# Scaling and splitting the late weights on GpSimd, router products padded to 128, and new step tables in an eight-core audio tower

## What was changed

The four steps `split_rows`, `vo_first`, `split_weights` and `split_mixture` go from VectorE's table to GpSimd's, with the same arithmetic; only the one-column factor of the biases stays on VectorE, inside `weight_scales`. The router's first layer computes 128 output rows where 32 are used, and its second layer multiplies all 128 rows, the other 96 of which are zero. The tables of all five engines are laid out anew: among other things VectorE takes up `centre1@1`, `signs@2` and `parts1@1` (and TensorE `xq@2` and `xt1@1`) before the weights' peaks, and the `warm` products go from 411 to 300. The diff is cut to the start of the tables and the functions; the bodies that GpSimd gains are those that VectorE loses.

```diff
 PE_STEPS = """
-warm@0.30 fold_heads@0.0 warm@0.5 xq@0 warm@0.16 spread_bn@0 conv@0 fold_heads@0.1 xq@1 warm@0.10 conv@1 warm@0.9
-turn_head_peaks@0 warm@0.18 xt1@0 spread_heads@0 turn_wo@0 warm@0.5 z@0.0 warm@0.10 max@0.0 fold_model@0 z@0.1 z@0.2
-warm@0.41 turn_weight_peaks@0 z@0.3 warm@0.3 max@0.1 spread_weights@0 warm@0.22 max@0.2 warm@0.43 max@0.3 warm@0.31
-max@0.4 shift@0.0 warm@0.20 max@0.5 warm@0.5 scores@0.0 max@0.6 scores@0.1 ctx@0.0 scores@0.2 ctx@0.1 max@0.7
...
+warm@0.30 fold_heads@0.0 warm@0.3 xq@0 warm@0.14 spread_bn@0 conv@0 fold_heads@0.1 xq@1 warm@0.10 conv@1 warm@0.9
+turn_head_peaks@0 warm@0.24 xt1@0 spread_heads@0 turn_wo@0 warm@0.3 z@0.0 warm@0.6 max@0.0 z@0.1 xq@2 max@0.1 z@0.2
+z@0.3 xt1@1 max@0.2 fold_model@0 warm@0.5 max@0.3 warm@0.41 turn_weight_peaks@0 warm@0.10 max@0.4 shift@0.0
+spread_weights@0 warm@0.5 max@0.5 warm@0.5 scores@0.0 max@0.6 scores@0.1 ctx@0.0 max@0.7 scores@0.2 ctx@0.1 max@0.8
...
-rh@3 e1@3.0 warm@0.8 rl@3 e1@3.1 e2@3.0 e1@3.2 e2@3.1 e2@3.2 warm@0.13 o@3.0 o@3.1 o@3.2 o@3.3
+warm@0.13 o@3.0 o@3.1 o@3.2 o@3.3
 """
 DVE_STEPS = """
-heads_first@0.0 heads_first@0.1 kernel_signs@0 signs@0 signs@1 conv@0 moments1@0 centre1@0 heads_peak@0 parts1@0
-heads_tops@0 conv@1 heads_split@0.0 heads_split@0.1 wo_turned@0 moments1@1 weight_peaks@0 max@0.0 weight_tops@0
-vo_first@0 max@0.1 weight_scales@0 max@0.2 split_rows@0 max@0.3 shift@0.0 centre1@1 max@0.4 split_mixture@0 max@0.5
-split_weights@0 max@0.6 signs@2 max@0.7 shift@0.1 causal_scales@0 max@0.8 signs@3 max@0.9 parts1@1 max@0.10 max@0.11
...
+heads_first@0.0 heads_first@0.1 signs@0 kernel_signs@0 signs@1 conv@0 moments1@0 centre1@0 heads_peak@0 parts1@0
+heads_tops@0 conv@1 moments1@1 heads_split@0.0 heads_split@0.1 centre1@1 signs@2 max@0.0 wo_turned@0 parts1@1
+max@0.1 signs@3 max@0.2 weight_peaks@0 max@0.3 shift@0.0 weight_tops@0 max@0.4 weight_scales@0 max@0.5
+causal_scales@0 max@0.6 max@0.7 shift@0.1 max@0.8 max@0.9 max@0.10 max@0.11 shift@0.2 max@0.12 max@0.13 max@0.14
+max@0.15 shift@0.3 max@1.0 max@1.1 max@1.2 max@1.3 shift@1.0 max@1.4 max@1.5 max@1.6 max@1.7 shift@1.1 sums@0
...
 """
 POOL_STEPS = """
-consts@0 root1@0 z_low@0.0 root1@1 z_low@0.1 z_low@0.2 z_low@0.3 z_low@1.0 z_low@1.1 z_low@1.2 z_low@1.3 vo@0.0
-vo@0.1 vo@0.2 vo@0.3 root2@0 root1@2 y@0.0 z_low@2.0 z_low@2.1 z_low@2.2 y@0.1 y@0.2 y@0.3 z_low@2.3 root3@0 vo@1.0
...
+consts@0 root1@0 vo_first@0 root1@1 z_low@0.0 z_low@0.1 z_low@0.2 z_low@0.3 split_rows@0 split_mixture@0
+split_weights@0 z_low@1.0 z_low@1.1 z_low@1.2 z_low@1.3 vo@0.0 vo@0.1 vo@0.2 vo@0.3 root1@2 root2@0 z_low@2.0
+z_low@2.1 z_low@2.2 y@0.0 y@0.1 y@0.2 y@0.3 z_low@2.3 root3@0 vo@1.0 vo@1.1 vo@1.2 vo@1.3 root2@1 root1@3 z_low@3.0
...
 """
 SP_STEPS = """
-rows@0 shift@0.0 shift@0.1 sums@0.0 shift@0.2 sums@0.1 shift@0.3 sums@0.2 shift@1.0 sums@0.3 shift@1.1 sums@1.0
...
+shift@0.0 rows@0 shift@0.1 sums@0.0 shift@0.2 sums@0.1 shift@0.3 sums@0.2 shift@1.0 sums@0.3 shift@1.1 shift@1.2
...
 """
         h3 = [sb(f"h3_{i}", [P, NB, D]) for i in range(2)]
 
 
-        r_hid = sb("r_hid", [RH, 512])
+        r_hid = sb("r_hid", [P, 512])
+        rw2_rows = sb("rw2_rows", [P, E1])
         r_max, r_sum, r_inv, r_top, r_top2, r_second, r_gap, r_e2, r_den, r_w1, r_w2 = (
             sb(n, [P, NB]) for n in ("r_max", "r_sum", "r_inv", "r_top", "r_top2", "r_second",
                                      "r_gap", "r_e2", "r_den", "r_w1", "r_w2"))
                 g.memset(sum_rows[0][:], 0.0)
                 g.memset(sum_rows[1][:], 0.0).then_inc(sum_rows_cleared, 1)
                 g.memset(vo_blocks[:], 0.0).then_inc(vo_spread, 1)
+                g.memset(r_hid[:], 0.0)
+                link(g.memset(rw2_rows[:], 0.0))
                 link(g.memset(causal[:], 1.0))
 
                 link(g.affine_select(out=causal[:], in_=causal[:], compare_op=ALU.is_ge, fill=0.0, base=0,
                 link(g.iota(rank_i[:], pattern=[[-1, E0]], base=E0, channel_multiplier=0))
                 g.memset(ones_rows[:], 1.0)
                 g.memset(bias_rows[:], 0.0).then_inc(consts_made, 1)
+
+            def split_rows(b, k):
+
+                pool.wait_ge(scales_made.sem, scales_made.at(0))
+                pool.wait_ge(weights_in, 16 * 5)
+                pool.wait_ge(consts_made, 2)
+                biases = row_in[:, 0:8]
+                link(g.tensor_scalar(biases, biases, row_factor[:, 0:1], None, ALU.mult))
+                link(g.tensor_copy(row_part[:, 0, :], biases))
+                link(g.tensor_tensor(row_rest[:, 0, :], biases, row_part[:, 0, :], ALU.subtract))
+                link(g.tensor_copy(row_part[:, 1, :], row_rest[:, 0, :]))
+                link(g.tensor_tensor(row_rest[:, 1, :], row_rest[:, 0, :], row_part[:, 1, :], ALU.subtract))
+                g.tensor_copy(row_part[:, 2, :], row_rest[:, 1, :]).then_inc(rows_split, 1)
+
+            def vo_first_off(b, k):
+
+                pool.wait_ge(weights_in, 16 * 5)
+                link(g.tensor_tensor(vo_w, vo_w, vo_first, ALU.subtract))
+                pool.wait_ge(vo_spread, 1)
+                for s in range(2):
+                    half = slice(s * D, (s + 1) * D)
+                    last = g.tensor_scalar(vo_blocks[half, :, s, :], vo_w[half], 1.0 / XS, None, ALU.mult)
+                link(last)
+
+            def split_weights(b, k):
+                pool.wait_ge(scales_made.sem, scales_made.at(0))
+                for s, (lo, hi) in enumerate(SEGMENTS):
+                    link(g.tensor_scalar(w_nrm[:, lo:hi], w_raw[:, lo:hi], rsigma[:, H0 + s:H0 + s + 1], WS, ALU.mult, ALU.mult))
+                link(g.tensor_copy(w_hi[:], w_nrm[:]))
+                link(g.tensor_tensor(w_lo[:], w_nrm[:], w_hi[:], ALU.subtract))
+                for c in range(2):
+                    g.tensor_copy(z_w[:, 0, c, :], w_hi[:, W_Z:W_V])
+                    g.tensor_copy(z_w[:, 1, c, :], w_lo[:, W_Z:W_V])
+                g.tensor_copy(hid_scale[:], unscale[:, SG_HID:SG_HID + 1])
+                g.tensor_scalar(rb1_c, rb1_c, rescale[0:RH, SG_R:SG_R + 1], None, ALU.mult)
+                g.tensor_scalar(rw2_rows[0:RH], rw2_w, unscale[0:RH, SG_R:SG_R + 1], None, ALU.mult)
+                g.tensor_scalar(eb1_c, eb1_c, rescale[:, SG_E:SG_E + 1], None, ALU.mult)
+                g.tensor_scalar(e2_w, e2_w, unscale[:, SG_E:SG_E + 1], None, ALU.mult).then_inc(ready, 1)
+
+            def split_mixture(b, k):
+                link(g.tensor_scalar(mix_w, mix_w, rsigma[:, SG_MIX:SG_MIX + 1], WS, ALU.mult, ALU.mult))
+                link(g.tensor_copy(mix_parts[0][:], mix_w))
+                g.tensor_tensor(mix_parts[1][:], mix_w, mix_parts[0][:], ALU.subtract).then_inc(mixture_split, 1)
 
             def inverse_root(which):
 
                     pool.wait_ge(stored[b % 2].sem, stored[b % 2].at(b // 2 - 1, 1))
                 tree(po_out, o_tmp[k % 2], E1, h3[b % 2][:, k], out_sb[b % 2][:, k], out_ready.sem(b, k))
 
-            steps = {"consts": more_consts, "z_low": head_low, "vo": add_heads,
+            steps = {"consts": more_consts, "split_rows": split_rows, "vo_first": vo_first_off,
+                     "split_weights": split_weights, "split_mixture": split_mixture, "z_low": head_low, "vo": add_heads,
                      "y": add_mixture, "o": add_out, **{f"root{i}": inverse_root(i) for i in (1, 2, 3, 4)}}
             for what, b, k in steps_of(POOL_STEPS):
                 steps[what](b, k)
                 if b >= 1:
 
                     act.wait_ge(router_logits.sem, router_logits.at(b - 1))
-                a.activation(r_hid[:], bank("rh", b)[0:RH, :], ACT.Relu,
+                a.activation(r_hid[0:RH, :], bank("rh", b)[0:RH, :], ACT.Relu,
                              bias=rb1_c).then_inc(router_hidden_in.sem, 1)
 
             def exp_router(b, k):
...
                 setup(v.reciprocal(hid_down[:], hid_bound[:]))
                 setup(v.tensor_scalar(hid_down[:], hid_down[:], HS, None, ALU.mult))
 
-                v.scalar_tensor_tensor(out=y_up[:], in0=hid_down[:], scalar=WS, in1=rsigma[:, SG_MIX:SG_MIX + 1],
-                                       op0=ALU.mult, op1=ALU.mult)
+                setup(v.scalar_tensor_tensor(out=y_up[:], in0=hid_down[:], scalar=WS, in1=rsigma[:, SG_MIX:SG_MIX + 1],
+                                             op0=ALU.mult, op1=ALU.mult))
                 setup(v.scalar_tensor_tensor(out=y_down[:], in0=hid_bound[:], scalar=1.0 / (HS * WS),
                                              in1=sigma[:, SG_MIX:SG_MIX + 1], op0=ALU.mult, op1=ALU.mult))
+
+                n = R_ALL // 8
+                setup(v.scalar_tensor_tensor(out=row_factor[:], in0=row_in[:, 8:9], scalar=y_up[0:n, 0:1], in1=row_in[:, 9:10],
+                                             op0=ALU.mult, op1=ALU.add))
 
                 setup(v.tensor_scalar(unscale[:], sigma[:], 1.0 / LIN, None, ALU.mult))
                 v.tensor_scalar(rescale[:], rsigma[:], LIN, None, ALU.mult).then_inc(scales_made.sem, 1)
```

(91 more changed lines are left out.)

83 lines of the change are left out of this document (10 added, 73 removed).

## The computation

```python
# per token of x [32, 512, 128] -> h [32, 510, 64]; the eight cores take 4 sequences each
h = batchnorm(conv1d(sign(x), sign(kernel)) + bias)            # 3 taps, 128 -> 64
n = layernorm(h)                                                # 8 heads, softmax over 510 keys
h = h + sum_h softmax((n Q_h^T)(n K_h^T)^T / 8) n VO_h
n = layernorm(h)
H = gelu_exact(n @ W1 + b1)                                     # 64 -> 256
p = softmax(H @ Wg + bg); e = argmax(p)                         # 8 experts, the top one
h = h + p[e] * (H @ Wd[e] + bd[e])
n = layernorm(h); L = (n Wq^T)(n Wk^T)^T; L = where(causal, L, 0)
h = h + (relu(L) / max(row, 1)) @ (n Wv^T) @ Wo^T
n = layernorm(h)
r = softmax(relu(n @ router_w1 + rb1) @ router_w2 + rb2)        # 64 -> 32 -> 6, top 2
w = softmax(top2(r))
h = h + sum_{e in top2} w_e * (relu(relu(n W1_e + b1_e) W2_e + b2_e) W3_e + b3_e)
```

## The kernel as it stood

| what | number |
|---|---|
| median of three runs | 321.35 us |
| the profiled execution: time, span of its slowest core | 319.51 us, 318.0 us |
| spans of the eight cores | 315.1 to 318.0 us |
| granted TensorE clock of the cores, share of full | 0.981 to 0.993 |
| TensorE (PE) busy | 291.7 us, 92% |
| VectorE (DVE) busy | 231.1 us, 73% |
| ScalarE (ACT) busy | 163.1 us, 51% |
| GpSimd (POOL) busy | 117.7 us, 37% |
| `warm` products | 411 |
| VectorE, from the start of `vo_first` to the next maximum | 29.27 to 31.23 us |
| VectorE, split of the biases up to the next maximum | 36.01 to 37.17 us |
| VectorE, split of the mixture up to the next maximum | 40.17 to 42.85 us |
| VectorE, split of the weights up to the next maximum | 43.98 to 48.43 us |
| router products, second layer: weight load and product of one | 187 ns, 249 ns, 32 of each, shape 32 rows x 128, 6 columns |

### Profiler output for the unedited kernel

One profiled execution on the slowest core, in us unless ns is written; L12 is line 12 of the kernel. 1 busy time (PEld: TensorE's weight loads), 2 busy tenths in 40 slices (PEclk: granted clock), 3 DMA queues, 4 the chain that ended last, 5 costly groups with the idle time before them and its releaser, 6 DMA issues.

```text
span 318.0 us, 5937 instructions; the slowest of 8 cores (315.1 to 318.0 us)
## 1 busy us (share of the span) xinstructions
PE 291.7 (92%) x2116; PEld 144.1 (45%) x2116; DVE 231.1 (73%) x598; ACT 163.1 (51%) x279; POOL 117.7 (37%) x236
## 2 busy tenths in 40 slices
PE   6988778889999989989999999999999999899993
PEld 6976622222253232235225335323536474576753
DVE  3479999666576953598997578978764888985755
ACT  1123035777645879344668833676941661324360
POOL 5706000021136106647201458710056546344443
PEclk9999979999999999999999999999999999999999
DMA  7600000000000000000000000000000000000000
GB/s 174 212 0 3 0 3 1 2 2 1 1 3 1 3 1 4 0 1 2 1 4 0 2 1 3 1 0 3 1 3 2 0 2 17 3 0 18 0 20 16
DMA packets 5813, 4.05 MB, mean 13 GB/s; under 512 B 3128, under 2 KB 5496, under 8 KB 5656
## 3 DMA queue, kind: packets, MB, share of 16 engines
q1 hardware_dynamic: 5656, 3.48, 4.3%
q10 hardware_dynamic: 128, 0.20, 0.3%
HBM read 3.05 MB, written 0.52 MB: 11 GB/s over the span
## 4 chain that ended last, share of the span: by engine, by line
PE 62%; DVE 21%; issue 6%; ACT 6%; POOL 2%; DMA 1%; POOLq 0%; DVEq 0%; ACTq 0%
PE g_bank L1282 22%; PE c_bank L1448 16%; PE s_bank L1432 13%; PE m_bank L1282 4%; DVE neg_max L1076 4%; ACT probs L770 2%; PE s_bank L1304 2%; DVE o_tmp L1243 1%; DMA attn_in<-attn_pack 1%; PE s_bank L1282 1%; DVE ln_stats L1012 1%; DVE part_sum L1110 1%; ACT hid L791 1%; ACT L770 1%; PE g_bank L1371 1%
## 5 line engine op out<-in xcount | busy, mean ns | idle before, releaser
L770 ACT ACTIVATE probs<-s_bank,exp_scale 128x512 f32<-128x512 f32 x128 | 81.1, 683 | 61.3 <-PE s_bank L1432 60.8
L1076 DVE TENSOR_REDUCE neg_max<-m_bank 128x2 f32<-128x1020 f32 x64 | 78.0, 1219 | 27.1 <-PE m_bank L1282 26.4
L1448 PE MATMUL c_bank<-probs,xn 128*64 128x512 f32 (+1 forms) x256 | 68.7, 621 | 0.5 <-ACT context L780 0.5
L1432 PE MATMUL s_bank<-z_all,xt 64*128 64x512 f16 x384 | 53.2, 383 | 4.1 <-ACT probs L770 2.3
L660 POOL TENSOR_TENSOR z_all<-z_whole,z_all 128x512 f16<-128x512 f32 x16 | 18.4, 1157 | 67.8 <-ACT z_whole L745 65.6
L650 POOL TENSOR_TENSOR ln_r<-ln_var,minus_half 128x4 f32<-128x4 f32 x16 | 17.0, 1060 | 68.3 <-DVE ln_var L1017 68.3
L1304 PE MATMUL s_bank<-idb 128*128 128x128 bf16 x411 | 32.2, 239 | 1.6 <-POOL idb L610 1.6
L1304 PEld LDWEIGHTS s_bank<-idb 128*128 128x128 bf16 x411 | 28.7, 109 | 5.8 <-issue 2.4
L1282 PE MATMUL m_bank<-xt,z_all 64*128 64x510 f16 x128 | 24.8, 384 | 7.0 <-DVE neg_max L1076 6.7
L1432 PEld LDWEIGHTS s_bank<-z_all,xt 64*128 64x128 f16 x384 | 14.0, 95 | 33.5 <-ACT probs L770 13.1
L1448 PEld LDWEIGHTS c_bank<-probs,xn 128*64 128x64 f32 (+1 forms) x256 | 13.1, 136 | 25.0 <-issue 23.4
(11 more groups left out here) (235 smaller groups left out, 482.2 us busy)
## 6 DMA issues: line engine op xcount, KB each, us to landing
wide<-wide_pack SPq DMA_DIRECT2D x1, 1164.0 KB
x_in<-x SPq DMA_DIRECT2D x4, 256.0 KB, 7.1
w_raw<-lin_pack SPq DMA_DIRECT2D x1, 400.0 KB
out<-out_sb SPq DMA_DIRECT2D x4, 96.0 KB
z_all<-shift_rows SPq DMA_DIRECT2D x16, 2.0 KB
sum_rows<-context SPq DMA_DIRECT2D x16, 4.0 KB
attn_in<-attn_pack ACTq DMA_DIRECT2D x1, 192.0 KB, 4.0
out<-out_sb SPq DMA_DIRECT2D x4, 31.5 KB
```

Source lines behind the costliest of these rows:

```text
L770: a.activation(probs[m % PROBS][:], s_bank[m % 2][:], ACT.Exp, scale=exp_scale[:, h:h + 1]).then_inc(probs_ready.sem, 1)
L1076: v.tensor_reduce(neg_max[:].rearrange("p (q s t) -> p q s t", q=PAIRS, s=2)[:, p, :, t], m_pair[:, :, 0:T], axis=AX, op=ALU.max, negate=T ...
L1432: last = t_.matmul(s_bank[s][:], xt1[b % 2][half(s), x_part, columns(j)], z_all[half(s), p, z_part, :], start=n == 0, stop=n == 2, skip_gr ...
L1448: last = t_.matmul(c_bank[s * D:(s + 1) * D, :], xn1[b % 2][0:keys, j, :], probs[(2 * q + s) % PROBS][0:keys, :], start=j == 0, stop=j == ...
```

## Measured

The edit saved 3.5% of the run time.

The changed kernel takes 309.86 us, the median of four runs (309.34 to 310.36), against 321.23 us for the kernel before on the same chip: a ratio of 0.9648, 95% interval 0.961 to 0.9685. It is 11.4 us faster, about twice the forecast.

What follows compares the result with a forecast made beforehand. VectorE was taken to bound the kernel from about 24 to 57 us, TensorE later. Of 10.25 us relieved, 5 to 7 would arrive, padding zero, tail plus or minus 1: 321.35 minus about 5.5 gives 316.0 us, range 311.5 to 320.5.

Steps and rivals of the forecast that it cites:

- VectorE bounds the start and is relieved of 10.25 us; 5 to 7 us of it reach the dense part: About 24 to 57 us: the change takes 10.25 us off VectorE, and 5 to 7 us reach TensorE's dense part.
- The middle only moves with the start; it does not get shorter: Dense stretch, TensorE busy 54.67 of 55 us from 200 to 255 us: it starts earlier, with no shortening of its own.
- The tail changes by plus or minus 1 us: End of the kernel: only its order changes, worth plus or minus 1 us.
- The filler that goes only makes room: TensorE: the 111 filler products removed fill idle time and free TensorE for VectorE's gain, adding nothing to it.
- The price on GpSimd, some 16 us and off the path: The moved steps take GpSimd some 16 us, off the path as it idles from 32 to 48 us.
- The router's padding at zero: Router products: same number of columns, still one after another, so padding costs zero.
- The rival, GpSimd slowing VectorE: GpSimd's long operations slow VectorE's maxima or delay its short steps; with new dense waits, near 323 us; chance of slower 0.10.

Runs made afterwards that it cites:

- the new start: The changed kernel with the new table order only up to about 53 us, the old order and its tail filler from there: 317.16 us, ratio 0.9867.

## Looking back

### Why the prediction was right on the direction and wrong on the size

**The main cause.** The kernel went from 321.2 to 309.9 us, and the larger part of the 11.4 us is the new order of the step tables behind the start. With the four steps moved to GpSimd and everything else left, the kernel took 317.65 us. With the old order kept only for the first 53 us and the new one from there (router padded), it took 310.17 us. So the moved steps alone gave 3.5 us, the new order behind the start 7.5 us, and the start of the tables 0.3 us, which is within the spread. Most of the 7.5 us is attention: from the 17th exponential to the end of the last contexts it is 174.4 us with the old order and 168.2 with the new.

**"VectorE bounds the start and is relieved of 10.25 us; 5 to 7 us of it reach the dense part": right in kind, too large in size.** With the relief alone a core went from its first maximum to its 17th exponential in 34.3 us instead of 38.2, so 3.9 us of the 10.25 arrived, and the time fell by 3.5 us. Behind that TensorE's old order held the maxima back: VectorE waited 3.13 us for the eighth, behind scores and contexts that waited for the exponential. With the new order and the steps put back on VectorE the kernel took 318.1 against 309.9 us. That is not the relief's worth in general: the new start does other work first and leaves the four steps between the fourth and the ninth maximum. There they made the way from the first maximum to the 17th exponential 43.0 us long (36.2 in the changed kernel), partly because the clock fell to 1.2 GHz behind the wait. The middle took 168.2 us there too.

**"The middle only moves with the start; it does not get shorter": this step failed, and it is the main miss.** It put at nothing what measured 6.0 us. I had read TensorE as full in the middle, as it was busy 54.67 of 55 us late in attention. That share hid two things. Between the 17th exponential and the end of the last contexts TensorE was idle 6.9 us before and 4.2 us after; before, these were mostly single waits for the exponential, the moved maxima and the heads' normalised rows. And a busy engine does not mean equal work. A change from one tile shape to another holds TensorE about 0.09 us (0.75 against 0.66 us for the same six products), and the new order has 161 such changes there instead of 180, an estimated 1.7 us. The trace agrees with what the Trainium skill says under "TensorEngine Tiling (Array Packing)", Key Properties: changing the tiling mode, and not only the tile, drains TensorE. Together this is 4.4 of the 6.0 us; the rest stays open. That the new order causes the gain is shown by the runs; that it does so by these waits and changes is read from the traces, as no run changed them one by one.

**"The tail changes by plus or minus 1 us": right on six of eight cores, and the other two were missed.** Behind the last context the kernel before took 77.7 us on six cores and the changed one 77.9 us on all eight. But two of the eight took 80.7 us before, with a granted clock of 0.66 from 285 to 295 us, and the slowest core sets the time. With the new tail alone behind the old middle the kernel took 316.91 us, 0.7 us under the relief alone, which is within the spread. With the old tail behind the new middle it took 314.12 us, 4.3 us over the changed kernel, but there all eight cores took 80.6 to 81.6 us, with a wait of 2.58 us at the seam and a granted clock down to 0.51 that neither kernel has. So of the 7.5 us about 6 are the middle. The remainder goes with the slow stretch near 290 us, and that it comes from the tail's order is not shown: the kernel with fewer filler products has the old tail and lacks the stretch too.

**The filler that goes only makes room: right that it adds nothing, but its reason was missed.** With the relief and 96 filler products less at the start the kernel took 317.74 us, against 317.65 us with them, and the start was 2.5 us slower (36.8 against 34.3 us). They held the clock: without them all eight cores ran at 1.2 GHz for more than half of the time between 32 and 48 us (0.57 of full in the slowest core), and real products lost what the filler had taken. The Trainium skill describes the two levels and that activity releases the throttle, under "TensorE: Matmul & The Clock Gate", What's actually happening; the trace agrees.

**The price on GpSimd, some 16 us and off the path: right.** The four steps took 17.1 us there. The mixture's three operations took 4.3 us and not 6.9, as the price of 2.3 us for each had been read off an operation with two inputs; the two with one input took 1.13 and 1.05 us.

**The router's padding at zero: nearly right.** Without it the kernel took 310.16 us, 0.3 us more, which is within the spread, and each core took 0.4 us more behind the last context. Each side of an unpadded router stage shows a step of 0.07 to 0.1 us in the trace, up to 16 of them; most of that estimated 1.1 to 1.6 us did not show in the time.

**The rival, GpSimd slowing VectorE, acted but was small.** It did not touch the maxima: the 64 of them averaged 1.219 us before and 1.220 us after. But while GpSimd scaled the mixture, two VectorE operations on 4 columns took 1.12 and 1.08 us instead of 0.23 each, on all eight cores, and they stand right ahead of the seventh maximum, for which TensorE then waited (2.18 us in the slowest core). So it cost at most 1.7 us at the start, and did not bring the time to the other side.

### What to carry to other kernels

A busy share near 100% is not a floor. Before calling a stretch bound, look at what stands between neighbours of different tile shape, and at every single wait: here a new order took attention through in 168.4 instead of 174.4 us with nearly the same number of products (1102 and 1105), where TensorE had been 96% busy. Measure stages inside one core, between marks of the work itself; comparing the slowest core of one profile with the slowest of another made 3.9 us look like 4.9. A run that joins the front of one order to the back of another pays for the seam as well: here the tail took 78.8 us behind one seam and 80.6 to 81.6 behind the other, against 77.9. Filler that looks like waste may be what keeps the clock; take it away only where real products take its place, and remember that one slow stretch on two of eight cores sets the time of the kernel.

### What the runs showed of the hardware that I had not expected

- A change of tile shape costs TensorE about 0.09 us, between 64 rows, 64 columns and the full array alike (0.32 against 0.23 us behind two maxima, 0.75 against 0.66 us behind six scores).
- A VectorE operation on a few columns can last as long as the GpSimd operation beside it. Both rows below end with the GpSimd operations that start at 41.70 (1.13 us) and 42.90 (1.05 us); where no GpSimd operation ran beside them, in the kernel before, they took 0.23 us each. The Trainium skill says under "SBUF — State Buffer", SBUF: two separate sides, that the two engines share a port pair that one of them holds for a whole instruction, the other blocking; the trace agrees. Timeline of VectorE in the changed kernel:

```profile
41.74 1.12 DVE L1009 TENSOR_SCALAR row_scale<-row_scale,sigma 128x4 f32<-128x4 f32 x1
42.89 1.08 DVE L1010 TENSOR_SCALAR row_scale<-row_scale,unscale 128x4 f32<-128x4 f32 x1
```

- The same instructions of the same kernel can meet the lower clock on some cores and not on others: between 285 and 295 us two of eight cores of the kernel before, two with the relief alone and two with the new start, but none of the changed kernel, none with the new tail alone, and none with 96 filler products fewer, which has the old tail. Why these and not others, the traces do not show.
